# Mamba-2 block: cumulated decay spread over the partitions by DMA through DRAM in place of matmuls

**Trace summary.** One profiled execution on the slowest core, in us unless ns is written; L12 is line 12 of the kernel. 1 busy time (PEld: TensorE's weight loads), 2 busy tenths in 40 slices (PEclk: granted clock), 3 DMA queues, 4 the chain that ended last, 5 costly groups with the idle time before them and its releaser, 6 DMA issues. The chain is left out here.

```text
span 3218.4 us, 55416 instructions
## 1 busy us (share of the span) xinstructions
PE 3125.1 (97%) x19320; PEld 2670.9 (83%) x19320; DVE 2251.5 (70%) x4300; ACT 1703.1 (53%) x3515; POOL 256.5 (8%) x260
## 2 busy tenths in 40 slices
PE   5999999999999999999967999999999999999999
PEld 5888888888888888888736888898888889888888
DVE  5898889888889888898866545554554555555454
ACT  4777777777777777777752322332333233233323
POOL 0111011011011110110100000000000000000000
PEclk9999999999999999999988999999999999999999
DMA  2010010010010100100041110111011011101100
GB/s 81 22 39 32 28 40 26 33 40 27 33 39 20 40 27 33 40 26 33 27 147 53 53 53 29 49 52 45 33 52 52 29 49 52 52 30 49 52 29 24
DMA packets 53585, 134.27 MB, mean 42 GB/s; under 512 B 8000, under 2 KB 8384, under 8 KB 52432
## 3 DMA queue, kind: packets, MB, share of 16 engines
q1 hardware_dynamic: 53472, 133.10, 11.6%
HBM read 82.75 MB, written 50.33 MB: 41 GB/s over the span
## 5 line engine op out<-in xcount | busy, mean ns | idle before, releaser
L1432 PE MATMUL q<-x2T_hi,fc 128*128 128x256 f32 x2048 | 519.2, 287 | 1.7 <-DVE zl L1594 1.0
L1433 PE MATMUL q<-x2T_lo,fc 128*128 128x256 f32 x2048 | 507.7, 281 | 0.0
L1444 PE MATMUL q<-proj,r_hi 128*128 128x512 f32 x1024 | 407.1, 398 | 0.0
L1444 PE MATMUL q<-proj,r_lo 128*128 128x512 f32 x1024 | 404.9, 395 | 0.0
L884 DVE SCALAR_TENSOR_TENSOR acc<-raw,cw,acc 128x256 f32<-128x256 f32 x960 | 393.3, 478 | 10.6 <-ACT acc L656 8.1
L109 PE MATMUL ps_x<-xnT_hi,w_hi 128*128 128x256 f32 x1280 | 392.7, 307 | 1.4 <-DVE xnT_lo L825 1.4
L1432 PEld LDWEIGHTS q<-x2T_hi,fc 128*128 128x128 f32 x2048 | 387.9, 189 | 2.4 <-DVE zl L1594 1.4
L1433 PEld LDWEIGHTS q<-x2T_lo,fc 128*128 128x128 f32 x2048 | 388.3, 190 | 0.0
L109 PE MATMUL ps_x<-xnT_hi,w_lo 128*128 128x256 f32 x1280 | 360.1, 281 | 0.0
L109 PE MATMUL ps_x<-xnT_lo,w_hi 128*128 128x256 f32 x1280 | 359.8, 281 | 0.0
L1490 ACT ACTIVATE x2T_hi<-q 128x512 fp32r<-128x512 f32 x64 | 34.9, 596 | 565.1 <-PE q L1413 565.1
(11 more groups left out here) (180 smaller groups left out, 6553.7 us busy)
## 6 DMA issues: line engine op xcount, KB each, us to landing
gated_dram<-y SPq DMA_DIRECT2D x64, 512.0 KB, 2.7
y_in<-gated_dram SPq DMA_DIRECT2D x32, 1024.0 KB, 6.1
x_in<-x_dram SPq DMA_DIRECT2D x32, 512.0 KB, 4.0
x<-x_dram SPq DMA_DIRECT2D x32, 512.0 KB, 3.7
out_dram<-o_buf SPq DMA_DIRECT2D x64, 256.0 KB, 2.1
w_raw<-w_in_dram SPq DMA_DIRECT2D x4, 1160.0 KB, 8.8
fc_src<-w_fc_dram SPq DMA_DIRECT2D x4, 1024.0 KB, 7.6
proj_src<-w_proj_dram SPq DMA_DIRECT2D x4, 1024.0 KB, 16.1
```

What stands on the lines that cost most here:

```text
L1432: pe.matmul(dst, w, xnT_hi[:, k, :], start=(k == 0), stop=False)
L1433: pe.matmul(dst, w, xnT_lo[:, k, :], start=False, stop=False)
L1444: ins = pe.matmul(ps_d[c][:, :], t[:, f, c * P:(c + 1) * P], proj[:, f, :], start=(f == 0 and t is r_hi), stop=(f == MF - 1 and t is r_lo))
```

**Starting point.**

| what | value |
|---|---|
| time, median of 3 | 3217.44 us (3215.88 to 3221.57) |
| the profiled execution: span | 3218.4 us |
| 60 to 1320 us, in phase 1: TensorE busy | 1246.97 of 1260 us, 7956 matmul instructions |
| the same: VectorE busy | 1120.69 us |
| the same: ScalarE busy | 940.77 us |
| the same: granted TensorE clock | 1.00 |
| the same: DMA share, rate | 0.09, 32 GB/s |
| ScalarE waits for the broadcast rows there | 56.5 us in 51 waits |
| TensorE waits for the masked decay there | 7.6 us in 10 waits |

**Reference program.**

```python
a = dtc * A                                  # (b, chunk, 128, 16 heads)
A_cs = jnp.cumsum(a, axis=2)
Lmat = jnp.exp(A_cs[:, :, :, None, :] - A_cs[:, :, None, :, :])
Lmat = jnp.where(causal[None, None, :, :, None], Lmat, 0.0)
CB = jnp.einsum('bcin,bcjn->bcij', Cc, Bc)
scores = CB[..., None] * Lmat * dtc[:, :, None, :, :]
y = jnp.einsum('bcijh,bcjhp->bcihp', scores, xc)
```

**Patch.**

`cum_copy` writes the transposed cumulated decay as one float32 row for each head (`acs_row`). The SyncE queue stores it to a scratch tensor in DRAM (16 KB for a unit) and, when that has landed, loads it back into `e_buf` with every partition reading the same 8 KB, 1 MB for each of the two chunks; each load also waits until the matmuls of the unit before have used that chunk's `e_buf`. ScalarE then works in place in `e_buf`, for each chunk when its quads are due. The broadcast matmuls, `sel`, `acsT` and `ps_b` are gone, the two banks go to `ps_x` (four in turn), and a mask covers eight heads where it covered four.

```diff
 
-        sel = sb("sel", [48, HEADS], F32R)
-        acsT = sb("acsT", [48, 2, TOK], F32R)
+        acs_row = sb("acs_row", [HEADS, 2, TOK])
         st = sb("st", [P, 2, CH, 6])
...
         ps_t = ps("ps_t")
-        ps_x = [ps(f"ps_x{i}") for i in range(2)]
-        ps_b = [ps(f"ps_b{i}") for i in range(2)]
+        ps_x = [ps(f"ps_x{i}") for i in range(4)]
         ps_y = [ps(f"ps_y{i}") for i in range(2)]
...
         cum_ps = sig("cum_ps", 1)
-        cum_step = sig("cum_step", 4)
+        cum_step = sig("cum_step", 2)
+        row_ready = sig("row_ready", 1)
+        row_stored = sig("row_stored", 16)
+        bc_loaded = [sig(f"bc_loaded{c}", 16) for c in range(CH)]
         cum_ready = sig("cum_ready", 1)
...
         def x_bank(u, use):
-            return ps_x[(u.b * NX + X_ORDER.index(use)) % 2]
+            return ps_x[(u.b * NX + X_ORDER.index(use)) % 4]
 
...
 
+                def store(u, c):
+                    wait(sp, y_ready, u, c + 1)
+                    sp.dma_start(yg_v[u.b, u.it, c], y[:, c, :]).then_inc(y_stored[c].sem, 16)
+
+                def spread_rows(u):
+                    if not u.exists():
+                        return
+                    wait(sp, row_ready, u, 1)
+                    for c in range(CH):
+                        wait(sp, bc_loaded[c], u.back(2), 16)
+                    sp.dma_start(acs_d[u.b].rearrange("c h i -> h c i"),
+                                 acs_row[:, u.b, :].rearrange("h (c i) -> h c i", c=CH)
+                                 ).then_inc(row_stored.sem, 16)
+                    wait(sp, row_stored, u, 16)
+                    for c in range(CH):
+                        wait(sp, intra_ps, u.back(1), (c + 1) * NQ)
+                        sp.dma_start(e_buf[:, c].rearrange("p q h i -> p (q h i)"),
+                                     acs_d[u.b, c].rearrange("h i -> (h i)").partition_broadcast(P)
+                                     ).then_inc(bc_loaded[c].sem, 16)
+
                 def step(u):
                     load(u.ahead(2))
-                    for c in range(CH):
-                        wait(sp, y_ready, u, c + 1)
-                        sp.dma_start(yg_v[u.b, u.it, c], y[:, c, :]).then_inc(y_stored[c].sem, 16)
-
+                    store(u, 0)
+                    spread_rows(u.ahead(1))
+                    store(u, 1)
+
+                spread_rows(Unit(0, 0))
                 over_units(sp, step)
...
 
-                    j = X_ORDER.index(use) - 2
+                    j = X_ORDER.index(use) - 4
                     w = u if j >= 0 else u.back(1)
...
 
-                def broadcast(u, pair):
-
-                    if not u.exists():
-                        return
-
-                    wait(pe, seg_ready, u, pair - 1)
-                    if pair == 0:
-                        wait(pe, cum_ready, u, 1)
-                    for h in range(2):
-                        head = 2 * pair + h
-                        ins = pe.matmul(ps_b[pair % 2][:, h * TOK:(h + 1) * TOK],
-                                        sel[:, head:head + 1].to_broadcast([48, P]),
-                                        acsT[:, u.b, :], start=True, stop=True)
-                    ins.then_inc(bc_ps.sem, 1)
-
                 def off_diagonal(u, c, g):
...
                         wait(pe, xdt_ready, u, c + 1)
-                    wait(pe, s_ready, u, c * NQ + q + 1)
+                    wait(pe, s_ready, u, c * G2 + q // 2 + 1)
                     for h in range(QUAD):
...
                     next_x(0)
-                    broadcast(u, 2)
-                    broadcast(u, 3)
                     next_x(1)
-                    broadcast(u, 4)
                     next_x(2)
-                    broadcast(u, 5)
                     off_diagonal(u, 0, 0)
                     next_x(3)
-                    broadcast(u, 6)
                     off_diagonal(u, 0, 1)
                     intra(u, 0, 0)
                     intra(u, 0, 1)
-                    broadcast(u, 7)
                     new_state(u, 0, 0)
...
                     next_turned(3)
-                    broadcast(n, 0)
-                    broadcast(n, 1)
                     next_turned(4)
...
 
-                def decay_exponent(u, pair):
-
-
-                    if not u.exists():
-                        return
-                    q = pair // 2
-                    wait(act, bc_ps, u, pair + 1)
-
-                    wait(act, intra_ps, u.back(1), NQ + q + 1)
-                    for h in range(2):
-                        head = 2 * pair + h
-                        for c in range(CH):
-                            o = h * TOK + c * P
-                            ins = act.activation(e_buf[:, c, q, head % QUAD, :],
-                                                 ps_b[pair % 2][:, o:o + P], ACT.Relu,
-                                                 bias=cum[:, u.b, 0, c, head:head + 1], scale=-1.0)
-                    ins.then_inc(seg_ready.sem, 1)
-
                 def decay_exp(u, c, q):
-                    if not u.exists():
-                        return
-                    wait(act, seg_ready, u, 2 * q + 2)
+
+                    if q == 0:
+                        wait(act, bc_loaded[c], u, 16)
+                        wait(act, cum_ready, u, 1)
+                    for h in range(QUAD):
+                        head = q * QUAD + h
+                        ins = act.activation(e_buf[:, c, q, h, :], e_buf[:, c, q, h, :], ACT.Relu,
+                                             bias=cum[:, u.b, 0, c, head:head + 1], scale=-1.0)
+                    ins.then_inc(gap_ready.sem, 1)
+                    wait(act, gap_ready, u, c * NQ + q + 1)
                     act.activation(e_buf[:, c, q], e_buf[:, c, q], ACT.Exp, scale=-1.0
                                    ).then_inc(e_ready.sem, 1)
 
                 def step(u):
                     n = u.ahead(1)
                     more = n.exists()
-                    if more:
-                        raw_copy(n, 0)
-                    decay_exponent(u, 2)
-                    decay_exponent(u, 3)
-                    decay_exp(u, 0, 1)
-                    if more:
-                        raw_copy(n, 1)
-                    decay_exponent(u, 4)
-                    if more:
-                        raw_copy(n, 2)
-                    decay_exponent(u, 5)
-                    decay_exp(u, 0, 2)
-                    decay_exponent(u, 6)
-                    if more:
-                        raw_copy(n, 3)
-                    decay_exponent(u, 7)
-                    decay_exp(u, 0, 3)
+                    for q in range(NQ):
+                        decay_exp(u, 0, q)
+                        if more:
+                            raw_copy(n, q)
                     if more:
...
                         x_tok_copy(n, 3)
-                        decay_exponent(n, 0)
-                        decay_exponent(n, 1)
-                        decay_exp(n, 0, 0)
                         x_tok_copy(n, 4)
...
                     wait(dve, cum_ps, u, 1)
+                    dve.tensor_copy(acs_row[:, b, :], accT).then_inc(row_ready.sem, 1)
                     dve.tensor_copy(cum[:, b, 0], acs).then_inc(cum_step.sem, 1)
-                    dve.tensor_copy(acsT[0:HEADS, b, :], accT).then_inc(cum_step.sem, 1)
                     dve.tensor_copy(cum[:, b, 2], tot).then_inc(cum_step.sem, 1)
                     wait(dve, cum_step, u, 1)
                     dve.tensor_tensor(cum[:, b, 1], tot, cum[:, b, 0], ALU.subtract
-                                      ).then_inc(cum_step.sem, 1)
-                    wait(dve, cum_step, u, 2)
-                    dve.tensor_tensor(acsT[32:32 + HEADS, b, :], accT, acsT[0:HEADS, b, :].bitcast(F32),
-                                      ALU.subtract).then_inc(cum_ready.sem, 1)
+                                      ).then_inc(cum_ready.sem, 1)
 
...
 
-                def mask(u, c, q):
-                    wait(dve, e_ready, u, c * NQ + q + 1)
-                    if q == 0:
+                def mask(u, c, g):
+
+                    wait(dve, e_ready, u, c * NQ + 2 * g + 2)
+                    if g == 0:
                         wait(dve, cbm_ready, u, c + 1)
-                    e = e_buf[:, c, q]
-                    dve.tensor_tensor(e, e, cbm[:, c:c + 1, :].to_broadcast([P, QUAD, P]), ALU.mult
+                    e = e_buf[:, c, 2 * g:2 * g + 2].rearrange("p q h i -> p (q h) i")
+                    dve.tensor_tensor(e, e, cbm[:, c:c + 1, :].to_broadcast([P, 2 * QUAD, P]), ALU.mult
                                       ).then_inc(s_ready.sem, 1)
...
                     scale_inputs(u, 0)
+                    next_conv(0)
                     mask(u, 0, 0)
-                    next_conv(0)
-                    mask(u, 0, 1)
                     next_conv(1)
                     from_state(u, 0, 0)
                     next_conv(2)
                     from_state(u, 0, 1)
```

(37 more changed lines are left out.)

**Forecast.** TensorE was taken to bound phase 1, with VectorE close behind. 3217 us less 70 for the matmuls' gain after waits, plus 8 for the DMA chain, gave about 3155 us, range 3105 to 3245.

**Outcome.** Run time went down by 3.3%.

The changed kernel takes 3110.14 us (median of 4, 3108.97 to 3111.60), the kernel before 3216.82 us on the same chip; the ratio is 0.967 (95% interval 0.965 to 0.968). The profiled execution spans 3107.2 us. The 107 us are 3.3 us for each of the 32 units, and all of them lie in phase 1: from the first to the last skip addition of VectorE it is 1521.9 us before and 1414.6 us after (108.7 to 1630.6 us, 104.2 to 1518.8 us).

A forecast was written before the change was run, and what follows sets the result against it.

The forecast's parts named there:

- The price of the matmuls: TensorE in phase 1: removing a unit's 16 broadcast matmuls frees 3.4 us, 110 us over 32 units if TensorE stayed the only limit.
- The unit of about 49 us: Phase 1 before the change: mean time of a 256-token unit, with TensorE busy nearly throughout and VectorE some 43 us.
- The step that failed: TensorE and VectorE, only 3 us of slack apart: a third of the gain lost to mutual waits, leaving 70 us.
- the merged masks: VectorE's masks, merged two by two: about the same time per element.
- The DMA chain: Row copy, 16 KB store, 1 MB load: lands near 1011 from the copy at 1001.4, before the convolution at 1016.1.
- the term of 5 to 10 us: Added DMA chain: a wait of a fraction of a microsecond part of the time, 5 to 10 us in all.
- The strongest rival, a slow load: Broadcast load takes 14 us or more instead of 6, first convolution waits some 6 us a unit: about 3275 us; slower overall 0.24.
- slack ahead of the convolution: Between the DMA chain with ScalarE's following 1.4 us of work and VectorE's first convolution: about 2 us left.

The follow-up runs named there:

- the one with the short skip addition: The changed kernel with VectorE's skip addition done for only 64 of 1024 columns, about 2.2 us less VectorE work in each unit; 3111.90 us, ratio 0.967.

**Why the forecast direction was right and the size too small.**

The main cause of the 107 us is that TensorE no longer does the 16 broadcast matmuls of a unit. Put back into the changed kernel, with a constant operand, a result that nobody reads and the projections on two banks again (which alone costs 16 us), they bring the time to 3223 us, which is all of the gain and 7 us more. But the removal alone is worth only 47 us (3169 us): it needs the masks at their new places in VectorE's list (two of four heads, or a large one of eight, where the changed kernel has them) and a VectorE that does not pause twice at the loop's edge. With the broadcasts gone and the large masks at the new places, and without the DMA path or more banks, the kernel takes 3105 us.

**The price of the matmuls.** The prediction took 3.4 us for a unit, 110 us in all, from 34.3 us of busy time over ten units. That was about right: from the kernel before to the one with no broadcasts and the new masks it is 114 us, 3.6 us for a unit. In the timeline a pair delays the next projection by 0.5 us, a little more than its busy time of 0.43 us. The unit of about 49 us that the prediction started from holds too (a turn of two took 98.4 us), though ten units in 500 us, as it reads them, would be 50.

**The step that failed: "I expect a third of the gain to be lost to waits of one on the other: 2.2 us per unit, 70 us in all."** The 2.2 us and 70 us are what the prediction expected to remain of 3.4 and 110, so 1.1 us of a unit was to be lost to waits between TensorE and VectorE. The unit became 3.3 us shorter, and next to nothing was lost; the prediction gave no wait from which its third was worked out. That the time, 3110 us, still lies in its range of 3105 to 3245 us is owed to the width of the range. In the changed kernel TensorE is still busy for 90.6 of 92 us of a turn of the loop. The idea was sound where the masks are as before: with the broadcasts left out and nothing else changed, 67 us of the 114 were lost (each kernel against the kernel before, timed beside it) to waits on VectorE and, in part, to the lower clock of TensorE behind them (0.98 against 1.00 over 100 to 1500 us). The prediction priced the merged masks by their elements alone and did not look at their places. The places are worth 26 us in the changed kernel: small masks at the old ones cost 27 us, with a wait of 1.1 us of TensorE in every unit (34.4 us in 30 waits), and small masks at the new ones cost 1 us, which is within the noise.

**What the prediction left out: two pauses of VectorE once in each turn of the loop.** In the kernel before VectorE stood 2.0 us before its first and 3.4 us before its second instruction of a turn (26.5 and 43.8 us in 13 turns), released by no other engine:

```profile
DVE cbm L902 <- issue: 26.5, 13, 2.2
DVE xdt L913 <- issue: 43.8, 13, 4.0
```

While TensorE sets the pace this costs nothing: the changed kernel with the matmuls put back has no second pause and took 3223 us. Without the broadcasts it does. With small masks at the new places and no broadcasts the second pause was there, 39.8 us in 13 turns, and the kernel took 3148 us; with large masks at the same places it was gone, and so were 42 us. The number of masks as such is not it: in the changed kernel both forms of mask pause once in a turn, and both take 3110 to 3111 us. The Trainium skill's page "Runtime: NRT & Kernel Launch", section "Instruction fetch mechanics", says that a taken branch whose target is outside the fetched pages makes the engine wait until that page has come by DMA. The trace agrees: both pauses stand at the jump back, and each ends a steady time after an 8 KB packet on a queue named `instruction`, 2.0 to 2.3 us for the first and 1.8 to 2.5 us for the second, in all 13 turns of the kernel before and of the one with nothing but the broadcasts left out. Where the second pause is missing, with the broadcasts left out and large masks, and in the changed kernel, the second packet comes too, but VectorE's second instruction starts 0.7 to 2.0 us before it. So whether there is a second pause goes with how much of the loop's start the first packet brings. No kernel moved the start of the loop and nothing else, so that edit is untried.

In the changed kernel the remaining pause is longer, 3.5 us instead of 2.0. There the packet starts 2.3 to 2.8 us after the jump, while the 1 MB loads are still moving. In the kernel before, where no transfer moves at the jump, it starts 1.0 to 1.3 us after it, and in the changed kernel with the first load made twice, where next to none does, 1.0 to 1.4 us. The prediction has no such term for its transfer.

**The DMA chain.** The prediction had the rows landing 9.6 us after the copy, and 5 to 10 us lost in all. ScalarE used them 6.6 us after the copy (1025.77 to 1032.40 us), it waited 2.0 us a unit for them, and VectorE's first convolution in a steady unit did not wait. The DMA path, the banks and the shorter VectorE list together, against the kernel without broadcasts and with large masks, make 3110 against 3105 us, and the intervals of the two ratios (0.965 to 0.968 and 0.963 to 0.966) overlap. That is the sum with the freed banks, though: on two banks the changed kernel took 3126 us, 21 us more than the kernel without the DMA path, so what the path brings with it costs more than the term of 5 to 10 us, and the banks gave most of it back. The strongest rival, a slow load, was the right thing to fear: it did not happen (6.0 us for 1 MB of one repeated 8 KB source, 6.1 us for 1 MB of distinct data), but with the load made twice the rows came 4.5 us later, the convolution waited 3.0 us a unit, and the time was 3212 us. So there was about 1.5 us of slack ahead of the convolution, where the prediction said 2. Of the 3.2 us that a unit then lost, 1.4 us is more idle time of TensorE, and the rest goes with its granted clock, 0.96 against 0.99.

**The banks and VectorE's list.** With two banks instead of four the changed kernel takes 3126 us. So the freed banks are worth 16 us beside the DMA path, while the kernel without that path reached 3105 us on two. With two banks TensorE waited for a bank until ScalarE had copied x (7.5 us in 30 waits) and until VectorE had read the cumulated decay (6.8 us in 30), neither of which it did with four. The first of these waits is as long in the kernel without that path (7.7 us in 31), so these waits do not account for the 16 us, and what does stays open. VectorE, 93% busy, looks like the next limit and is not: 2.2 us less of it in each unit left the time at 3112 us, and VectorE waited for ScalarE's exponentials instead (50.0 us in 53 waits, against 3.3 us in 4 in the changed kernel).

**What to carry to other kernels.**

Taking work from the engine that sets the pace pays only as far as the next engine hands over its results in time, and what decides that is the place of an instruction in the in-order list, and idle time that had been hidden, more than the busy shares. Look in the profile for pauses of the other engines that cost nothing yet, above all at a loop's edge, and price them before forecasting how much of a gain survives. A transfer that replaces matmuls is cheap as long as its landing stays ahead of the first consumer; measure that slack by making the transfer twice, and look for what else moves through the DMA engines at that time, such as the instructions of the next turn.

**What the runs showed of the hardware.**

- 1 MB laid over 128 partitions from one 8 KB source in DRAM landed in 6.0 us, as 1 MB of distinct rows did (6.1 us). The 16 KB store ahead of it landed in 1.4 us.
- After an idle stretch of 1.36 us, during otherwise full work, TensorE's granted clock was 0.59 in the next 2.6 us and 0.79 in the 3.0 us after, and projections of 256 columns started 0.21 us apart instead of 0.12. In the kernel without broadcasts and with small masks at the new places a gap of 1.32 us was followed by matmuls of the usual length (1.13 us for a pair), so such a gap does not always do it.
- ScalarE's Relu of 128 columns took 0.32 us a piece in a run of them from SBUF and 0.28 us from PSUM (325.5 and 286.4 us over 1024). The Trainium skill's page "VectorE: DVE Perf Modes", section "The TRN2 errata — SBUF-src ops pay a fixed extra latency per instruction", lists a larger fixed cost for ScalarE from SBUF than from PSUM in its errata-adjusted cycle table; the trace agrees in direction.
- VectorE pauses at each jump back of a loop of two units in every kernel here, 2.0 us on average (26.5 us in 13) in the kernel before, 3.5 us in the changed one, 4.7 us in the one with the short skip addition. An 8 KB packet on the DMA queue `instruction` starts on average 1.1 us after the jump in the kernel before, with no transfer in flight, 2.6 us in the changed one and 3.7 us with the short skip addition, with 1 MB loads in flight, and VectorE's first instruction follows 2.1 us after the packet's start in all three.
